# First attention of a vision transformer tower: the add of distances with scale -1 and a running minimum, exponentials with scale -1

## The chip, the cores and the metric

The kernel runs on the 8 cores of one Trainium2 chip. Each core works on 8 of the 64 images, alone: the cores exchange nothing. The time is device microseconds of the slowest core.

## The reference

A tower of depth one over 64 images of 3 x 224 x 224, all in fp32. Each image is cut into 196 patches, embedded to 192 features with a class token in front (197 tokens) and a position added. Then

```
h = h + attn(layernorm(h))        # 8 heads of 96, bias by distance between tokens
h = h + ffn(layernorm(h))         # 12 gated heads of 64, with norms of q and k

# attn, the part that the change touches:
logits = einsum('bhqd,bhkd->bhqk', q, k) * scale
logits = logits + pos_bias        # one value per head and clipped distance
attn   = softmax(logits, axis=-1)
out    = einsum(einsum(attn, v), w_o)
```

"First attention" below is this one; "second attention" is the gated one, whose logits have no bias by distance.

## The kernel before, in words

A core runs its 8 images one after the other in a pipeline: the first attention of an image overlaps the second attention of the one before. The 197 tokens lie as two tiles of 99 and 98 rows (`TILES`, `ROWS`). For each head n (`HEADS`, 64 of the first attention and 96 of the second in each core) the steps are:

1. `score` on PE (TensorE): q k^T for both row tiles into one of two PSUM banks `bank_s`. Before it writes, `bank_s_free` waits until the bank's last user was read.
2. `maxes` on VectorE (DVE). In the first attention, for each row tile: a fused instruction adds the distances `dist` (SBUF) to the scores (PSUM), writes the logits to `prob` (SBUF), and keeps their running maximum, which a second, short instruction (DVE_READ_ACCUMULATOR2) writes to `negmax`; then one `tensor_scalar` over 99 x 2 elements multiplies the two maxima by -1. In the second attention one `tensor_reduce` gives the negated maxima directly from PSUM.
3. `exps` on ScalarE (ACT): exp(x + negmax) per row tile, with the sum of the row in `psumr`. It waits for `s_max`.
4. `recip` on VectorE, `scale` on GpSimd (POOL): the reciprocal of the sums, times the exponentials.
5. `transpose_p` on PE, `pt_copy` on ScalarE, `mix` on PE, `ctx_copy` on ScalarE.

Each engine runs its steps in a fixed order. The order is that of a table of due times written into the kernel (`PE_ORDER`, `ACT_ORDER`, `DVE_ORDER`, `POOL_ORDER`, `SP_ORDER`, built by `in_order`); an engine waits in place until what a step needs is there. All `maxes` stand in `DVE_ORDER` in the order of n.

At the start of a core the setup runs beside the first image: weights are loaded in fp32 and split into a high and a low part (`w1_high`, `w2_high`, `w2_low`), and means are taken out of the columns of the second attention's weights (`head_means` on VectorE, L1813 and L1816; `centre` on POOL, L2117). The first attention of image 0 begins when the distances have been read back from DRAM. In its midst, ScalarE also runs `x_thirds` for image 1 (L1692, three copies that place a third of the pixels in other partitions), and PE the embedding `embed` of image 1 (L1366, 24 matmuls), which waits for these copies. Around there the orders read:

```
ACT:  pt_copy 1, pt_copy 2, exps 4, ctx_copy 1, pt_copy 3, ctx_copy 2, x_thirds(image 1), w2_high, exps 5
DVE:  recip 3, maxes 4, maxes 5, recip 4, maxes 6, maxes 7
POOL: scale 3, centre, scale 4, centre, scale 5
PE:   mix 1, transpose_p 3, mix 2, score 6, score 7, mix 3, transpose_p 4, embed(image 1)
```

Three semaphores matter: `s_max` counts heads whose negated maximum is there; `s_logit` counts heads of the first attention whose scores were read out of the bank; `s_exp` counts heads whose exponentials are done.

Of the kernel before, what the change touches and what calls it, by code (L numbers as in the profile page):

```python
# [14 lines left out]
ALU = mybir.AluOpType  # L15
# [13 lines left out]
SEQ = PATCHES + 1  # L29
# [10 lines left out]
TILES = 2  # L40
HALF = PATCHES // TILES
ROWS = HALF + 1
# [858 lines left out]
def placed(img, table, of):  # L901

    return {what: [PERIOD * img + at for at in of.get(img, {}).get(what, offsets)] for what, offsets in table.items()}


HEADS = [Head("a", img, h, at) for img in range(IMAGES) for h, at in enumerate(placed(img, {"a": A_AT}, A_AT_OF)["a"])]
# [56 lines left out]
    return HEADS[n - 1].unit + 1 if n else 0  # L963


def attention_heads_before(n):

    return sum(head.att for head in HEADS[:n])


class Steps:

    def __init__(self, sem):
# [10 lines left out]
def vit_kernel(nc, x, tok_w, tok_b, cls, pos, w_q, w_k, w_v, w_o, rel_emb, qkv_w, qkv_b,  # L984
# [3 lines left out]
    with ExitStack() as ctx:  # L988
        def sb(name, shape, dt=F32):
            return ctx.enter_context(nc.sbuf_tensor(name, shape, dt))  # L990
# [4 lines left out]
        def sem(name):  # L995
            return ctx.enter_context(nc.semaphore(name))
# [12 lines left out]
        dist = sb("dist", [DIST_ROWS, AH, ROWS + SEQ])  # L1009
# [23 lines left out]
        qkt_fourth = [sb(f"qkt_fourth{g}", [AD, 2, COLS]) for g in range(GROUPS)]  # L1033

        prob = [sb(f"prob{i}", [ROWS, TILES, COLS]) for i in range(4)]
        negmax = [sb(f"negmax{i}", [ROWS, 2 * TILES]) for i in range(4)]
        psumr = [sb(f"rowsum{i}", [ROWS, TILES]) for i in range(4)]
        rec = [sb(f"rec{i}", [ROWS, TILES]) for i in range(4)]

# [85 lines left out]
        s_v1 = [sem("s_v1_dve"), sem("s_v1_act")]  # L1125
        s_qkt = sem("s_qkt")
        s_score = sem("s_score")
        s_logit = sem("s_logit")
        s_max = sem("s_max")
        s_exp = sem("s_exp")  # L1130
        s_rec = sem("s_rec")
# [23 lines left out]
        def after(eng, sem_, value):  # L1155

            if value > 0:
                eng.wait_ge(sem_, value)

        def wtok_bank(n):  # L1160

            return (bank_t + bank_c + bank_s)[n]
# [172 lines left out]
        def _(pe):  # L1335
# [10 lines left out]
            for n in range(PW // 2):  # L1346
                for i in range(4):
                    w, half = 2 * n + i // 2, i % 2
                    cols = wtok_rows[:, half, :].rearrange("e (k w) -> e w k", w=PW)[:, w, :]
                    ins = nc.tensor.transpose(wtok_bank(n)[0:96, i * 96:(i + 1) * 96], cols, ident[0:96, 0:96])  # L1350
# [136 lines left out]
            def bank_s_free(n):  # L1487

                user = HEADS[n - BANKS_S] if n >= BANKS_S else None
                if user and user.att:  # L1490
                    pe.wait_ge(s_logit, attention_heads_before(user.n + 1))
                elif user:
                    pe.wait_ge(s_exp, user.n + 1)

            def score(n):

                head = HEADS[n]
                bank_s_free(n)
                if head.att:
                    h = head.i  # L1500
                    pe.wait_ge(s_qkt, ev(head.img, CHUNKS, chunk_of(h)))
                    turned_head = qkt_fourth[h // 4] if h % 4 == IN_GROUP else qkt[chunk_of(h) % 2]
                    q, k = turned_head[:, 0, :], turned_head[:, 1, :]
                    for r in range(TILES):
                        ins = nc.tensor.matmul(bank_s[n % BANKS_S][0:ROWS, r * COLS:(r + 1) * COLS],  # L1505
                                               q[:, TILE_AT[r]], k, start=True, stop=True)
                    ins.then_inc(s_score, 1)
                    return

                bank_s_free(n + 1)  # L1510
                pe.wait_ge(s_ft, ev(head.img, FH, head.i + 1))
                qk = turned_qk[head.i // 2 % 2]
                for r in range(TILES):
                    for a in range(2):
                        rows = slice(a * FD, (a + 1) * FD)
                        ins = nc.tensor.matmul(bank_s[(n + a) % BANKS_S][0:ROWS, r * COLS:(r + 1) * COLS],  # L1516
                                               qk[rows, 0, TILE_AT[r]], qk[rows, 1, :], start=True, stop=True)
                        if r == 1:
                            ins.then_inc(s_score, 1)
# [58 lines left out]
        def _(act):  # L1578
# [68 lines left out]
            def exps(n):  # L1647

                head = HEADS[n]
                act.wait_ge(s_max, n + 1)  # L1650
                if not head.att:
                    after(act, s_pt, n - 3)
                for r in range(TILES):
                    a = prob[n % 4][:, r, 0:SEQ] if head.att else bank_s[n % BANKS_S][0:ROWS, r * COLS:r * COLS + SEQ]
                    ins = nc.scalar.activation(prob[n % 4][:, r, 0:SEQ], a, ACT.Exp,  # L1655
                                               bias=negmax[n % 4][:, r:r + 1],
                                               accum_out=psumr[n % 4][:, r:r + 1])
                ins.then_inc(s_exp, 1)

# [75 lines left out]
        def _(dve):  # L1735
# [14 lines left out]
            for n in range(1, PW // 2, 2):  # L1750
# [4 lines left out]
                for third in range(3):  # L1755
                    rows = slice(third * TOK_THIRD, (third + 1) * TOK_THIRD)
                    ins = nc.vector.tensor_copy(wtok[2 * TOK_K:, third::3, :],
                                                wtok_bank(n)[rows, 0:2 * DIM].rearrange("k (w e) -> k w e", w=2))
# [208 lines left out]
            def maxes(n):  # L1967

                head = HEADS[n]
                dve.wait_ge(s_score, n + 1)  # L1970
                bank = bank_s[n % BANKS_S]
                nm = negmax[n % 4]
                if head.att:
                    if n == 0:
                        dve.wait_ge(s_dist, DIST_ROWS // SKEWED * 16)
                    after(dve, s_pt, n - 3)
                    dve.sem_inc(s_apart, 1)
                    for r in range(TILES):
                        ins = nc.vector.tensor_tensor_reduce(  # L1979
                            prob[n % 4][:, r, 0:SEQ], bank[0:ROWS, r * COLS:r * COLS + SEQ],  # L1980
                            dist[0:ROWS, head.i, (1 - r) * ROWS:(1 - r) * ROWS + SEQ], 1.0, -3.0e38, ALU.add, ALU.max,
                            nm[:, 2 + r:3 + r])
                    ins.then_inc(s_logit, 1)
                    dve.wait_ge(s_logit, attention_heads_before(n + 1))
                    nc.vector.tensor_scalar(nm[:, 0:TILES], nm[:, 2:4], -1.0, None, ALU.mult).then_inc(s_max, 1)  # L1985
                else:

                    after(dve, s_exp, n - 3)
                    nc.vector.tensor_reduce(nm[:, 0:TILES], bank[0:ROWS, 0:2 * COLS]  # L1989
                                            .rearrange("p (t k) -> p t k", t=TILES)[:, :, 0:SEQ],  # L1990
                                            AX.X, ALU.max, negate=True).then_inc(s_max, 1)
# [46 lines left out]
            for what, a, i in DVE_ORDER:  # L2038
                if what == "maxes":
                    maxes(a)  # L2040
                elif what == "recip":
                    recip(a)
# [127 lines left out]
```

## Time and profile before

| | us |
|---|---|
| median of 2 runs | 596.67 (595.85 to 597.49) |
| the profiled execution | 595.9 |
| its span on the slowest core (core 1) | 594.1 |
| spans of all cores | 591.3 to 594.1 |
| PE busy, core 1 | 557.9 (94%) |
| VectorE busy | 381.4 (64%) |
| ScalarE busy | 414.6 (70%) |
| POOL busy | 259.7 (44%) |

The span runs from the first to the last instruction of a core; the profiled time is that of the whole execution around it. Busy time of an engine is the time in which one of its instructions ran. PE's busy time counts matmuls at whatever clock they had. The clock column, PEclk, is the granted clock of PE as a share of full speed: 1.00 is 2.4 GHz and 0.50 is 1.2 GHz. In the chain of waits each piece is followed back to what released it. In the lists of instructions by time, a number in brackets is the idle time of the engine just before, with what ended it.

### The profile page before, as it was taken

The page shows a single profiled execution, that of the slowest core. Times are in us where ns is not written, and L with a number is a line of the kernel's source. Part 1 is how long each engine was busy: PE and PEld are TensorE (multiplying, and loading weights), DVE is VectorE, ACT ScalarE, POOL GpSimd, SP SyncE. Part 2 cuts the span into 40 slices and gives each one's busy share as a digit, 9 for nine tenths or more (in the row PEclk, how much of TensorE's full clock was granted, in tenths as well). Part 3 has the DMA queues.
Part 4 walks back from the last instruction along what each step waited for, and adds up shares of the span by engine and source line. Part 5 has one row for each costly group of instructions (what it writes and reads, how often), then busy time and mean ns, then how long its engine had stood idle before and what let it go on. Part 6 is the DMA issues. An engine that isn't in the chain of part 4 may idle for free.

```text
span 594.1 us, 12277 instructions; the slowest of 8 cores (591.3 to 594.1 us)
## 1 busy us (share of the span) xinstructions
PE 557.9 (94%) x3894; PEld 480.4 (81%) x3894; DVE 381.4 (64%) x1289; ACT 414.6 (70%) x1248; POOL 259.7 (44%) x240
## 2 busy tenths in 40 slices
PE   5867889999999999999999999999999999999687
PEld 5856878887898887987898778988898888977556
DVE  2636667875686557755785557676686668658641
ACT  3337736888678667788759767778768777875382
POOL 3015434743373337432563236333462348436341
PEclk9896899999999999999999899999999999999697
DMA  8799330030004000040004000030000000000000
GB/s 184 128 139 220 85 60 2 1 81 3 0 12 81 2 1 2 2 92 1 1 12 81 2 2 1 11 81 2 2 2 12 2 1 1 11 2 2 10 2 11
DMA packets 26721, 19.95 MB, mean 34 GB/s; under 512 B 10694, under 2 KB 26075, under 8 KB 26465
## 3 DMA queue, kind: packets, MB, share of 16 engines
q1 hardware_dynamic: 26657, 19.17, 16.4%
q8 instruction: 32, 0.52, 0.4%
q14 instruction: 32, 0.26, 0.2%
HBM read 17.75 MB, written 1.41 MB: 32 GB/s over the span
## 4 chain that ended last, share of the span: by engine, by line
PE 80%; ACT 6%; DVE 4%; POOL 3%; DMA 2%; issue 2%; SPq 2%; DVEq 0%; ACTq 0%
PE bank_q L1388 18%; PE bank_t L1527 9%; PE bank_q L1459 7%; PE bank_c L1542 7%; PE bank_s L1516 7%; PE bank_s L1505 6%; PE bank_q L1366 6%; PE bank_c L1553 6%; PE bank_q L1477 5%; PE bank_q L1395 5%; PE bank_q L1468 3%; ACT ximg L1692 2%; ACT prob L1655 2%; DMA ximg<-in_x 1%; DMA late<-in_L_ffn_wg_w 1%
## 5 line engine op out<-in xcount | busy, mean ns | idle before, releaser
L2108 POOL TENSOR_TENSOR prob<-prob,rec 99x394 f32<-99x394 f32 x160 | 145.2, 912 | 217.2 <-DVE rec L2003 136.0
L1664 ACT ACTIVATE probt<-bank_t 99x396 f32<-99x396 f32 x160 | 77.4, 499 | 31.6 <-PE bank_t L1527 26.9
L1655 ACT ACTIVATE prob<-bank_s,negmax 99x197 f32<-99x197 f32 x192 | 79.3, 426 | 19.3 <-DVE negmax L1989 16.8
L2102 POOL TENSOR_TENSOR ss<-ss,eps_pow 99x12 f32<-99x12 f32 x32 | 73.8, 2313 | 43.3 <-DVE ss L1900 43.0
L1527 PEld LDWEIGHTS bank_t<-ident,prob 99*99 99x99 f32 x640 | 74.1, 171 | 14.1 <-issue 7.4
L1527 PE MATMUL bank_t<-ident,prob 99*99 99x99 f32 x640 | 82.8, 259 | 2.2 <-POOL prob L2108 2.2
L1989 DVE TENSOR_REDUCE negmax<-bank_s 99x2 f32<-99x394 f32 x96 | 51.8, 564 | 31.3 <-PE bank_s L1516 28.5
L1655 ACT ACTIVATE prob<-prob,negmax 99x197 f32<-99x197 f32 x128 | 57.3, 451 | 11.6 <-DVE negmax L1985 10.1
L1979 DVE CUSTOM_DVE_ANT_0 prob<-bank_s,dist 99x197 f32<-99x197 f32 x128 | 41.4, 360 | 21.9 <-PE bank_s L1505 10.5
L1642 ACT ACTIVATE late<-bank_q,aff 128x198 f32<-128x198 f32 x96 | 44.4, 520 | 15.3 <-PE bank_q L1468 14.6
L1542 PE MATMUL bank_c<-probt,values 99*96 99x198 f32 (+1 forms) x256 | 53.9, 335 | 0.8 <-ACT probt L1664 0.7
L1388 PE MATMUL bank_q<-w_lo_a,xh 128*99 128x512 f32 (+2 forms) x112 | 48.5, 433 | 3.0 <-DVEq L1197 2.8
L1516 PE MATMUL bank_s<-late 64*99 64x198 f32 x384 | 46.0, 359 | 4.9 <-ACT prob L1655 3.1
L1366 PE MATMUL bank_q<-wtok,ximg 128*99 128x192 f32 (+1 forms) x192 | 39.4, 361 | 7.6 <-ACT ximg L1692 7.6
L1867 DVE TENSOR_TENSOR qk<-bank_q,bqk 99x512 f32<-99x512 f32 x48 | 33.1, 689 | 20.7 <-PE bank_q L1388 20.1
L1553 PE MATMUL bank_c<-probt,values 98*64 98x198 f32 (+1 forms) x384 | 44.2, 355 | 1.4 <-ACT probt L1664 1.4
L1366 PEld LDWEIGHTS bank_q<-wtok,ximg 128*99 128x99 f32 (+1 forms) x192 | 36.3, 260 | 10.1 <-issue 9.0
L1542 PEld LDWEIGHTS bank_c<-probt,values 99*96 99x96 f32 (+1 forms) x256 | 38.5, 164 | 5.0 <-issue 2.3
L1505 PE MATMUL bank_s<-qkt 96*99 96x198 f32 x192 | 41.5, 341 | 0.3 <-ACT prob L1655 0.2
L1388 PE MATMUL bank_q<-w_hi_a,xl 128*99 128x512 f32 (+2 forms) x112 | 41.0, 366 | 0.0
L1388 PE MATMUL bank_q<-w_lo_c,xh 128*99 128x512 f32 (+2 forms) x112 | 40.8, 365 | 0.0
L1388 PE MATMUL bank_q<-w_hi_c,xh 128*99 128x512 f32 (+2 forms) x112 | 40.8, 365 | 0.0
(143 smaller groups left out, 1268.6 us busy)
## 6 DMA issues: line engine op xcount, KB each, us to landing
ximg<-in_x SPq DMA_DIRECT2D x24, 196.0 KB, 4.1
ximg<-in_x SPq DMA_DIRECT2D x24, 189.0 KB, 4.9
qk<-in_L_ffn_qkv_w SPq DMA_DIRECT2D x1, 1152.0 KB, 11.6
dist<-dist_ext SPq DMA_DIRECT2D x7, 148.0 KB, 7.2
bqk<-in_L_ffn_qkv_b SPq DMA_DIRECT2D x1, 594.0 KB
out<-h1b SPq DMA_DIRECT2D x8, 74.2 KB
out<-h1b SPq DMA_DIRECT2D x8, 73.5 KB
dist<-in_L_tok_W SPq DMA_DIRECT2D x2, 288.0 KB, 3.8
```

Of the source, the lines that this page charges most:

```text
L1366: ins = nc.tensor.matmul(bank[0:KEYS[r], 0:DIM], cols, wtok[:, w, :], start=(w == 0), stop=(w == TOK_W - 1))
L1388: ins = nc.tensor.matmul(bank_out, a[:, TILE_AT[t]], b[:, cols], start=(i == 0), stop=(i == len(tt) - 1))
L1505: ins = nc.tensor.matmul(bank_s[n % BANKS_S][0:ROWS, r * COLS:(r + 1) * COLS], q[:, TILE_AT[r]], k, start=True, stop=True)
L1516: ins = nc.tensor.matmul(bank_s[(n + a) % BANKS_S][0:ROWS, r * COLS:(r + 1) * COLS], qk[rows, 0, TILE_AT[r]], qk[rows, 1, :], start=True, ...
L1527: ins = nc.tensor.transpose(bank_t[n % BANKS_T][0:ROWS, kt_ * COLS + r * ROWS:kt_ * COLS + (r + 1) * ROWS], prob[n % 4][:, r, TILE_AT[kt_] ...
L1542: ins = nc.tensor.matmul(context_of(head.unit, slice(0, AD)), v1[head.img % 2][0:keys, kt_, head.i * AD:(head.i + 1) * AD], probt[n % PROB ...
L1553: ins = nc.tensor.matmul(context_of(head.unit, slice(a * FD, (a + 1) * FD)), v2[head.img % 2][0:keys, kt_, f * FD:(f + 1) * FD], probt[(n ...
L1655: ins = nc.scalar.activation(prob[n % 4][:, r, 0:SEQ], a, ACT.Exp, bias=negmax[n % 4][:, r:r + 1], accum_out=psumr[n % 4][:, r:r + 1])
L1664: nc.scalar.activation(probt[n % PROBTS][:, :, :].rearrange("p a n -> p (a n)"), bank_t[n % BANKS_T][0:ROWS, 0:2 * COLS], ACT.Copy).then_i ...
L1989: nc.vector.tensor_reduce(nm[:, 0:TILES], bank[0:ROWS, 0:2 * COLS] .rearrange("p (t k) -> p t k", t=TILES)[:, :, 0:SEQ], AX.X, ALU.max, ne ...
L2102: nc.gpsimd.tensor_tensor(b, a, eps_pow[0:ROWS, 0:n], ALU.pow).then_inc(done, 1)
L2108: nc.gpsimd.tensor_tensor(pr, pr, rec[n % 4][:, :].unsqueeze(2).to_broadcast([ROWS, TILES, SEQ]), ALU.mult).then_inc(s_prob, 1)
```

## The change

The fused instruction gets scale -1, a start value of 3.0e38 and a minimum where it had scale 1, -3.0e38 and a maximum. So it writes minus the logits, and its accumulator is the minimum of those, which is minus the maximum of the logits: `negmax` is there without a further step. The `tensor_scalar` with -1 is gone, with the wait of VectorE on its own `s_logit` ahead of it, and `negmax` is two columns wide in place of four. The exponentials of the first attention read minus the logits and have scale -1, so they compute exp(-(-logit) + negmax). The semaphore `s_logit` is gone: `bank_s_free` waits for `s_max` when the bank's last user was a head of the first attention. Instructions in the second attention are the same; their exponential now has its scale of 1.0 written out.

```diff
@@ -963,11 +963,6 @@
     return HEADS[n - 1].unit + 1 if n else 0
 
 
-def attention_heads_before(n):
-
-    return sum(head.att for head in HEADS[:n])
-
-
 class Steps:
 
     def __init__(self, sem):
@@ -1033,7 +1028,7 @@
         qkt_fourth = [sb(f"qkt_fourth{g}", [AD, 2, COLS]) for g in range(GROUPS)]
 
         prob = [sb(f"prob{i}", [ROWS, TILES, COLS]) for i in range(4)]
-        negmax = [sb(f"negmax{i}", [ROWS, 2 * TILES]) for i in range(4)]
+        negmax = [sb(f"negmax{i}", [ROWS, TILES]) for i in range(4)]
         psumr = [sb(f"rowsum{i}", [ROWS, TILES]) for i in range(4)]
         rec = [sb(f"rec{i}", [ROWS, TILES]) for i in range(4)]
 
@@ -1125,7 +1120,6 @@
         s_v1 = [sem("s_v1_dve"), sem("s_v1_act")]
         s_qkt = sem("s_qkt")
         s_score = sem("s_score")
-        s_logit = sem("s_logit")
         s_max = sem("s_max")
         s_exp = sem("s_exp")
         s_rec = sem("s_rec")
@@ -1488,7 +1482,7 @@
 
                 user = HEADS[n - BANKS_S] if n >= BANKS_S else None
                 if user and user.att:
-                    pe.wait_ge(s_logit, attention_heads_before(user.n + 1))
+                    pe.wait_ge(s_max, user.n + 1)
                 elif user:
                     pe.wait_ge(s_exp, user.n + 1)
 
@@ -1654,6 +1648,7 @@
                     a = prob[n % 4][:, r, 0:SEQ] if head.att else bank_s[n % BANKS_S][0:ROWS, r * COLS:r * COLS + SEQ]
                     ins = nc.scalar.activation(prob[n % 4][:, r, 0:SEQ], a, ACT.Exp,
                                                bias=negmax[n % 4][:, r:r + 1],
+                                               scale=-1.0 if head.att else 1.0,
                                                accum_out=psumr[n % 4][:, r:r + 1])
                 ins.then_inc(s_exp, 1)
 
@@ -1975,14 +1970,13 @@
                         dve.wait_ge(s_dist, DIST_ROWS // SKEWED * 16)
                     after(dve, s_pt, n - 3)
                     dve.sem_inc(s_apart, 1)
+
                     for r in range(TILES):
                         ins = nc.vector.tensor_tensor_reduce(
                             prob[n % 4][:, r, 0:SEQ], bank[0:ROWS, r * COLS:r * COLS + SEQ],
-                            dist[0:ROWS, head.i, (1 - r) * ROWS:(1 - r) * ROWS + SEQ], 1.0, -3.0e38, ALU.add, ALU.max,
-                            nm[:, 2 + r:3 + r])
-                    ins.then_inc(s_logit, 1)
-                    dve.wait_ge(s_logit, attention_heads_before(n + 1))
-                    nc.vector.tensor_scalar(nm[:, 0:TILES], nm[:, 2:4], -1.0, None, ALU.mult).then_inc(s_max, 1)
+                            dist[0:ROWS, head.i, (1 - r) * ROWS:(1 - r) * ROWS + SEQ], -1.0, 3.0e38, ALU.add, ALU.min,
+                            nm[:, r:r + 1])
+                    ins.then_inc(s_max, 1)
                 else:
 
                     after(dve, s_exp, n - 3)
```

## Rows read from the trace of the kernel before

**Rows 1.** The page, part 1: busy time, share of the span, instructions.
```profile
PE 557.9 (94%) x3894; PEld 480.4 (81%) x3894; DVE 381.4 (64%) x1289; ACT 414.6 (70%) x1248; POOL 259.7 (44%) x240
```

**Rows 2.** Spans and granted clock, by core.
```profile
core 0: 592.4 us, clock 0.971
core 1: 594.1 us, clock 0.966
...
core 3: 592.8 us, clock 0.965
```

**Rows 3.** Stretches of core 1: PE, PEld, DVE, ACT, POOL busy, then PEclk.
```profile
66.00:68.00 2.00, 2.00 (x8) 1.79 (x7) 1.44 (x2) 2.00 (x8) 0.01 (x1) 0.50 0.00 0
350.00:400.00 50.00, 50.00 (x359) 44.90 (x358) 35.02 (x129) 37.39 (x119) 22.28 (x20) 1.00 0.12 28
```

**Rows 4.** VectorE: busy us, mean ns of one; then ns min/median/max.
```profile
L1985 DVE TENSOR_SCALAR negmax<-negmax 99x2 f32<-99x2 f32 x64 | 18.9, 295 | 2.2
...
L1979 DVE CUSTOM_DVE_ANT_0 prob<-bank_s,dist x128: 344/359/369, 45.8 to 508.2; 99x197 f32<-99x197 f32 x128
...
L1985 DVE TENSOR_SCALAR negmax<-negmax x64: 169/170/1826, 46.5 to 508.6; 99x2 f32<-99x2 f32 x64
...
L1999 DVE RECIPROCAL rec<-rowsum x64: 143/166/169, 50.1 to 511.6; 99x2 f32<-99x2 f32 x64
```

**Rows 5.** ScalarE lines of core 1 with and without a scale.
```profile
L1591 ACT ACTIVATE w_hi_a<-qk x3: 835/845/846, 20.3 to 29.3; 128x768 fp32r<-128x768 f32 x3
...
L1655 ACT ACTIVATE prob<-bank_s,negmax 99x197 f32<-99x197 f32 x192 | 79.3, 426 | 19.3 <-DVE negmax L1989 16.8 <-ACT late L1642 0.9 <-ACT qkt_fourth L1631 0.7
...
L1642 ACT ACTIVATE late<-bank_q,aff 128x198 f32<-128x198 f32 x96 | 44.4, 520 | 15.3 <-PE bank_q L1468 14.6 <-ACT qkt_fourth L1631 0.2 <-ACT late L1642 0.2
```

**Rows 6.** Chain that ended last, core 1, 43 to 80 us.
```profile
59.29 1.80 DVE negmax L1985
...
61.11 0.99 ACT prob L1655 x4
...
62.95 0.54 ACT ximg L1692
...
65.39 5.96 PE bank_q L1366 x24
```

**Rows 7.** Core 1 near 60 us: ACT, POOL, DVE, PE in turn.
```profile
58.67 0.89 ACT L1664 ACTIVATE probt<-bank_t 99x396 f32<-99x396 f32 x2
...
59.58 1.47 POOL L2117 TENSOR_TENSOR qk<-qk,setup_mean 128x768 f32<-128x768 f32 x1
...
60.99 0.35 DVE L1979 CUSTOM_DVE_ANT_0 prob<-bank_s,dist 99x197 f32<-99x197 f32 x1
...
60.32 0.83 PE L1542 MATMUL bank_c<-probt,values 99*96 99x198 f32 x4
...
63.51 0.51 PE L1527 MATMUL bank_t<-ident,prob 99*99 99x99 f32 x4
```

**Rows 8.** Core 0 ACT and PE, then core 3 PE, around the embedding.
```profile
61.92 0.89 ACT L1664 ACTIVATE probt<-bank_t 99x396 f32<-99x396 f32 x2
62.95 0.46 ACT L1655 ACTIVATE prob<-prob,negmax 99x197 f32<-99x197 f32 x1
...
67.26 4.41 PE L1366 MATMUL bank_q<-wtok,ximg 128*99 128x192 f32 x24 [0.49 <-ACT ximg L1692]
...
66.87 4.41 PE L1366 MATMUL bank_q<-wtok,ximg 128*99 128x192 f32 x24 [1.37 <-ACT ximg L1692]
```

**Rows 9.** PE of core 1, then of core 3, near 335 us.
```profile
335.17 1.44 PE L1516 MATMUL bank_s<-late 64*99 64x198 f32 x8 [1.37 <-ACT late L1642]
...
335.19 0.92 PE L1516 MATMUL bank_s<-late 64*99 64x198 f32 x8 [1.37 <-ACT late L1642]
```

**Rows 10.** Issue of the second image's loads; the page, part 6.
```profile
38.40 7.63 SPq L1219 DMA_DIRECT2D ximg<-in_x  x6
...
ximg<-in_x SPq DMA_DIRECT2D x24, 189.0 KB, 4.9
```

## Prediction

> **What bounds the kernel now.** I read the part of the page with the busy shares first: PE is busy for 557.9 us, 94% of the span, and no other engine is over 70% [rows 1]. The reader is to see that whatever this change saves on VectorE and ScalarE is saved on engines that are not the bound. The table by stretches says where PE leaves room: between 350 and 400 us it is busy for 50.00 of 50.00 us [rows 3], and so in most stretches between 80 and 550 us. The room lies in the start, where the first image's attention runs beside the last setup of weights, and in the tail behind 550 us, which has second-attention heads alone and is not touched.
>
> Third, the spans by core, since the time is that of the slowest: core 1 needs 594.1 us, core 3 592.8, core 0 592.4 [rows 2]. So whatever helps core 1 alone is worth no more than 1.3 us, until cores 3 and 0 set the end.
>
> Last, the chain that ended last. In core 1 it goes through one of the negations that are removed, and only at the start: at 59.29 us one takes 1.80 us, the exponentials follow at 61.11, the third-copies of the next image's pixels at 62.95, and the embedding matmuls at 65.39 [rows 6]. Behind 75 us no line of `maxes` for the first attention is on the chain.
>
> **The change, part by part.**
>
> *The negation goes (64 instructions).* Their busy time is 18.9 us at a mean of 295 ns, but the median of one is 170 ns: 64 x 0.170 = 10.9 us, so 8.0 us are instructions that stood still, the worst for 1826 ns [rows 4]. They stood still beside a POOL multiply or subtract that reads and writes SBUF: the one at 59.29 ends at 61.09, with POOL's subtract, 59.58 + 1.47 = 61.05 [rows 6, 7]. The question is whether that stall goes or is handed to the next VectorE instruction. Neither the fused add (344 to 369 ns over 128) nor the reciprocal (143 to 169 ns over 64) ever shows it [rows 4], and these two stand next in VectorE's order. So I take it as gone: VectorE loses 18.9 of its 381.4 us [rows 1, 4]. In most of the kernel this is worth nothing, since PE has no gap there [rows 3]; the matmuls hide it.
>
> The Trainium skill (SBUF — State Buffer, section "Who interferes with whom") has a rule for this: the shared port pair of VectorE and GpSimd is an exclusive lock, `tensor_scalar` can take it in a two-port mode, and an instruction with at most one SBUF input outside these modes never does. The fused add has one input in PSUM. By that rule the stall goes; were it that any VectorE instruction waits for POOL, the next one would inherit the 1.80 us and this step would give nothing. The trace agrees with the rule.
>
> *What the start gains in core 1.* Without the negation the minimum is there at about 59.29. ScalarE is busy with two copies until 58.67 + 0.89 = 59.56 [rows 7], so the exponentials start there, 1.55 us before 61.11 [rows 6]. Next late is PE: the second context copy needs the matmul that ends at 60.32 + 0.83 = 61.15 [rows 7]. With it the third-copies start at about 61.5 where they had 62.95 [rows 6], 1.45 us earlier, and the embedding, which follows 2.44 us behind them, at 63.95. PE's own work ends at 63.51 + 0.51 = 64.02 [rows 7], less the little that a matmul before it waited for ScalarE, so it is no later limit. That is 65.39 - 63.95 = 1.44 us, and the PE gap of 1.36 us all but closes. The pixels are no limit either: their loads are all issued by 38.40 + 7.63 = 46.03 us and land in some 5 us [rows 10].
>
> *The clock in that place.* Behind its gap core 1's embedding runs at 0.50 of the full clock (1.2 GHz) between 66 and 68 us [rows 3] and takes 5.96 us; in core 3 behind an equal gap of 1.37 us, and in core 0 behind 0.49 us, it takes 4.41 us at the full 2.4 GHz [rows 6, 8]. With the gap at some 0.1 us I expect no fall, and 5.96 - 4.41 = 1.55 us back in core 1, at least nothing if the fall comes anyway. I take 1.5. Core 1 then ends at 594.1 - 1.44 - 1.5 = 591.2 us.
>
> *The other cores.* Core 3 can gain no more than its gap, 1.37 us [rows 8], and I take some 1.1, because its copies and matmuls before the exponentials lie later against the negation: 592.8 - 1.1 = 591.7. Core 0 gains least: its two copies end at 61.92 + 0.89 = 62.81 and its exponentials start at 62.95, so they can move by 0.14 to 0.2 us; its gap of 0.49 us is the most [rows 8]. That gives 592.4 - 0.2 = 592.2, at best 591.9. So core 0 becomes the slowest and the span of the slowest falls from 594.1 to 592.1, by 2.0 us.
>
> *Minimum for maximum, with scale -1.* The trace has no such form. The nearest row is the same fused instruction with maximum, 359 ns, and its least is 344 [rows 4]; were it to need a separate pass for the sign, the nearest price is one more 170 ns instruction. Between -0.015 and +0.17 us each, four of them in the start's chain: -0.06 to +0.7 us. I take 0, the same instruction in shape and operands.
>
> *Exponentials with scale -1.* Also not shown. A copy with a scale other than one and two without lie within 11 ns of each other [rows 5]; the other end is a ScalarE instruction of nearly this size whose scale comes from a tile, 520 against 426 ns [rows 5], 0.09 us each. Four in the start's chain: 0 to 0.4 us, and 128 x 0.094 = 12 us on ScalarE in all, which has 180 us idle. A gain is excluded as far as a constant operand takes no work away. I take 0.
>
> *Semaphores.* The score matmul waits for `s_max` of its bank's last user in place of `s_logit`. Both come from the second fused add of that head, and the orders have the heads' `maxes` in sequence, so nothing waits longer. VectorE loses its wait on itself. With one answer: 0.
>
> **The rivals.**
>
> *Another wait takes the place, or the clock falls elsewhere: no change.* For it: core 1 and core 3 have the same gap of 1.37 us before the scores near 335 us, yet core 1's eight matmuls behind it take 1.44 us and core 3's 0.92 [rows 9]. That gap stays, at another moment. Each core that meets it with a fall loses about what core 1 lost at the embedding, 1.55 us. In core 3 that is 591.7 + 1.5 = 593.2, in core 0 592.2 + 1.5 = 593.7, 0.4 us under today's: 596.3 us. Against it: only some cores show such falls.
>
> *Slower.* The same mechanism in two places: core 0 or core 3, which have no fall today at the start, get one there, because their work arrives in another pattern, and one at the gap near 335 us as well. The place is core 0's embedding, the price 1.5 us and again 1.5: 592.2 + 3.0 = 595.2, 1.1 us over today's slowest, or 597.8 us. It decides as soon as both falls meet in one of these cores. Against it: core 0's embedding already stands behind a shorter gap than core 3's and neither fell [rows 8].
>
> *The new forms cost what their upper bounds say.* Then the start loses 0.7 + 0.4 = 1.1 us of its gain and PE hides the rest: 594.7 + 1.1 = 595.8. If the sign costs more than that on both engines in every head, ScalarE could come near the bound in stretches; past 600 us, with hardly a chance.
>
> *More than forecast.* No core meets a fall near 335 us, core 0 gains its whole 0.49 us, and a few of the small gaps of PE between 80 and 350 us shrink by 1 us in all: 594.7 - 0.3 - 1.0 = 593.4, and less with luck in the tail.
>
> **How the numbers follow.** The profiled execution took 595.9 us around a span of 594.1, so 1.8 us lie outside; with the slowest span at 592.1 it would take 593.9. The median of the two runs shown is 596.67, 0.8 above the profiled one, so the forecast is 596.67 - 2.0 = 594.7 us. Chances: the forecast 0.5, no change 0.22, more than forecast 0.15, slower 0.08, costly forms 0.05. The range from 592.6 to 597.2 holds all but the slower case and the ends of two others. About 2% (12 us) is what a measurement of this kernel can tell from no change; no case but a far end of the costly forms reaches it: same 0.98.
>
> **What the next profile would show.** No negation line; fused adds at about 359 ns and exponentials as long as now; the stalls of 1.6 to 1.8 us at no reciprocal and no fused add. In the chain near 60 us the fused adds followed at once by exponentials; an embedding that starts near 64 us in core 1 behind a gap of under 0.5 us and takes 4.4 us; core 0's start nearly unmoved, and a slowest core that is no longer core 1. Wrong would be: the gap stays at 1.3 us (another producer was behind it), a reciprocal or a multiply of POOL that takes the stall, the fall of the clock at an unchanged or a new place, or longer fused adds.

## The result, and the profile after

The changed kernel takes 595.59 us (median of 28 runs), the kernel before 597.88 us (median of 27 runs taken beside them). The ratio is 0.9969 [0.9962, 0.9976], which is 1.85 us less. The ratios and mean spans here are taken only from runs that no slower state of the chip disturbed, so a ratio is not the quotient of the two medians. A second measurement of the same kernel gave 0.9973 [0.9959, 0.9987]. The forecast was 594.7 us, in a range of 592.6 to 597.2, and no difference of 2%.

The profiled execution took 596.16 us. Its busy times, which answer to [rows 1], then its spans, which answer to [rows 2]:

```profile
PE 555.8 (94%) x3894; PEld 478.7 (81%) x3894; DVE 364.8 (61%) x1225; ACT 414.7 (70%) x1248; POOL 258.9 (44%) x240
```

```profile
core 0: 591.7 us, clock 0.968
core 1: 590.9 us, clock 0.968
...
core 3: 594.3 us, clock 0.960
```

VectorE has 64 instructions fewer and 16.6 us less; ScalarE and POOL are where they were. The slowest core is now core 3, at the lowest clock of all. One profile's slowest core says little: its span is 594.3 us where that of before was 594.1. So I compare means over the eight cores and over many runs. The mean span of the changed kernel is 592.01 us (standard error 0.07). For the kernel before, the runs beside these have no spans on record; in the runs beside the first four experiments they are 593.18 us in the mean (0.12), 1.17 us more. In the second measurement, where both are on record, the two stand 1.46 us apart (593.13 and 591.67).

The stretches of core 1 that answer to [rows 3] (busy PE, PEld, DVE, ACT, POOL, then PEclk): the stretch behind the start of the embedding, and the steady state.

```profile
65.00:67.00 2.00, 2.00 (x14) 2.00 (x13) 1.34 (x2) 2.00 (x8) 0.00 (x0) 1.00 0.76 159
350.00:400.00 50.00, 50.00 (x364) 45.04 (x363) 34.14 (x129) 37.19 (x121) 23.62 (x22) 1.00 0.12 28
```

The clock there is 1.00 where it was 0.50. The lists of VectorE and ScalarE in core 1 (ns min/median/max), to set beside [rows 4, 5]; the last line is that of the kernel before:

```profile
L1975 DVE CUSTOM_DVE_ANT_0 prob<-bank_s,dist x128: 336/359/368, 46.9 to 504.5; 99x197 f32<-99x197 f32 x128
...
L1993 DVE RECIPROCAL rec<-rowsum x64: 144/165/167, 50.6 to 507.9; 99x2 f32<-99x2 f32 x64
...
L1649 ACT ACTIVATE prob<-prob,negmax x128: 442/448/472, 49.5 to 507.3; 99x197 f32<-99x197 f32 x128
...
L1655 ACT ACTIVATE prob<-prob,negmax x128: 442/448/472, 49.1 to 511.0; 99x197 f32<-99x197 f32 x128
```

The new forms cost nothing: 359 ns in the median for the fused add and 448 for the exponential, as before. And neither successor of the negation took over its stall: no fused add is over 368 ns and no reciprocal over 167.

Now the place near 60 us in core 1, by engine: VectorE, POOL, ScalarE, then PE. It answers to [rows 6, 7].

```profile
59.18 0.36 DVE L1975 CUSTOM_DVE_ANT_0 prob<-bank_s,dist 99x197 f32<-99x197 f32 x1
59.47 0.08 DVE L1975 DVE_READ_ACCUMULATOR2_ANT negmax<- 99x1 f32 x1
...
59.88 1.47 POOL L2111 TENSOR_TENSOR qk<-qk,setup_mean 128x768 f32<-128x768 f32 x1
...
59.23 0.89 ACT L1659 ACTIVATE probt<-bank_t 99x396 f32<-99x396 f32 x2
60.01 0.46 ACT L1649 ACTIVATE prob<-prob,negmax 99x197 f32<-99x197 f32 x1
...
61.76 0.33 ACT L1673 ACTIVATE ctx<-bank_c 96x198 f32<-96x198 f32 x1 [0.16 <-PE bank_c L1536]
62.12 2.32 ACT L1687 ACTIVATE ximg<-ximg 32x392 f32<-32x392 f32 x3
...
62.90 0.84 PE L1536 MATMUL bank_c<-probt,values 99*96 99x198 f32 x4
63.58 0.51 PE L1521 MATMUL bank_t<-ident,prob 99*99 99x99 f32 x4
64.58 4.41 PE L1360 MATMUL bank_q<-wtok,ximg 128*99 128x192 f32 x24 [0.49 <-ACT ximg L1687]
```

The minimum of head 4 is there at 59.47 + 0.08 = 59.55, and its exponentials start at 60.01, back to back with the copies of ScalarE: they no longer wait for VectorE. The copies of pixels then wait for a context copy, and that for PE (the bracket of 0.16), so PE's own chain sets their start. The embedding begins behind a gap of 0.49 us. In the chain of waits of core 3, the slowest, no piece of VectorE is left in this place:

```profile
62.41 0.91 PE bank_c L1536 x4
...
63.67 0.69 PE bank_c L1536 x4
...
64.38 0.33 ACT ctx L1673
...
64.74 0.53 ACT ximg L1687
...
67.19 4.40 PE bank_q L1360 x24
```

The gap is 0.48 to 0.50 us in all eight cores, and the embedding takes 4.41 us in all. Before, six had a gap of 1.36 to 1.38 and three of these (1, 4, 7) took 5.96 or 5.97 us (cores 0 and 3 stand in [rows 8]).

How much earlier a core's embedding starts is another matter than its gap, and it differs much. Counted from the first transposes of probabilities, it started 13.62 to 13.66 us behind them in all eight cores before; after, 12.24 to 13.75. The stretch from the one to the other, in cores 4 and 0 before, in cores 4 and 7 after, and in core 5 of a later kernel that has the change and a fill near 335 us (PEclk is the third number from the end):

```profile
52.07:65.70 13.63, 11.53 (x66) 10.14 (x67) 11.23 (x37) 9.69 (x29) 6.19 (x6) 0.86 0.79 184
53.60:67.26 13.66, 12.61 (x66) 11.61 (x67) 10.14 (x37) 9.72 (x29) 6.18 (x6) 0.75 0.72 181
...
51.85:64.09 12.24, 11.19 (x66) 10.32 (x67) 6.74 (x27) 9.63 (x29) 6.15 (x6) 0.85 0.95 207
52.10:65.85 13.75, 12.71 (x67) 11.67 (x67) 6.83 (x27) 9.64 (x29) 6.18 (x6) 0.75 0.74 176
...
54.87:65.67 10.80, 9.76 (x67) 8.79 (x67) 6.74 (x27) 9.64 (x29) 6.15 (x6) 1.00 0.81 193
```

Before, the stretch takes the same time at 0.86 and at 0.75 of the clock: at 0.86 the stalled negation sets it, and at 0.75 PE's own matmuls would need about as long (13.57 us in core 0 after). After, it takes 10.80, 12.24 and 13.75 us at 1.00, 0.85 and 0.75: PE's own matmuls set it. So the earlier start is worth 1.4 us in core 4 and nothing in core 7, though the gap shrank from 1.38 us to 0.49 and 0.48 in both.

Near 335 us, where [rows 9] stands, here are core 0, then core 3:

```profile
335.09 0.92 PE L1510 MATMUL bank_s<-late 64*99 64x198 f32 x8 [1.37 <-ACT late L1636]
...
335.58 1.57 PE L1510 MATMUL bank_s<-late 64*99 64x198 f32 x8 [1.39 <-ACT late L1636]
```

Cores 3, 5 and 6 now meet the fall of the clock there; before they were 1, 4 and 7. Each loses 1.5 us to it (216.1 us from here to 550 us, against 214.6 in the other five). In this profile core 3 is the slowest because it starts its embedding last and meets this fall too.

The time by stages, mean over the cores of one profile each:

| stage | before | after | change |
|---|---|---|---|
| first transposes of probabilities (core 1: 51.77, after 52.25) to start of embedding | 13.64 | 12.83 | -0.8 |
| fall of the clock behind the embedding's gap (3 of 8 cores, 1.40 each) | 0.53 | 0 | -0.53 |
| next embedding to 232 us | 124.20 | 124.07 | -0.13 |
| 335 us to 550 us, cores without a fall | 214.77 | 214.58 | -0.19 |
| tail behind 550 us | 42.38 | 42.78 | +0.4 |

They add up to -1.25, near the -1.17 of the spans. Why the tail is 0.4 us longer was not found.

### The profile page after: what moved, and what is told of

Same layout as the page of the kernel before. It is cut to its first block, busy times and chain, and to the rows that moved or that the text cites. A ratio compares the mean times of both kernels' runs of the same rounds, so it can differ in the third digit from the quotient of the medians.

```text
span 594.3 us, 12213 instructions; the slowest of 8 cores (590.2 to 594.3 us)
## 1 busy us (share of the span) xinstructions
PE 555.8 (94%) x3894; PEld 478.7 (81%) x3894; DVE 364.8 (61%) x1225; ACT 414.7 (70%) x1248; POOL 258.9 (44%) x240
## 4 chain that ended last, share of the span: by engine, by line
PE 81%; ACT 6%; DVE 3%; DMA 3%; POOL 3%; issue 2%; SPq 2%; DVEq 0%; ACTq 0%
PE bank_q L1382 18%; PE bank_t L1521 9%; PE bank_q L1453 8%; PE bank_c L1536 7%; PE bank_s L1499 7%; PE bank_s L1510 7%; PE bank_q L1360 6%; PE bank_c L1547 6%; PE bank_q L1471 5%; PE bank_q L1389 5%; PE bank_q L1462 3%; ACT ximg L1687 2%; ACT prob L1649 2%; DMA ximg<-in_x 2%; DMA late<-in_L_ffn_wg_w 1%
## 5 line engine op out<-in xcount | busy, mean ns | idle before, releaser
L1649 ACT ACTIVATE prob<-bank_s,negmax 99x197 f32<-99x197 f32 x192 | 79.5, 426 | 19.0 <-DVE negmax L1983 16.6
L1499 PE MATMUL bank_s<-qkt 96*99 96x198 f32 x192 | 41.5, 341 | 0.3 <-ACT prob L1649 0.2
L1622 ACT ACTIVATE qkt<-bank_q 96x396 f32<-96x396 f32 x48 | 23.7, 494 | 24.9 <-PE bank_q L1453 24.0
```

## The experiments

Every ratio is to the kernel before, run beside it on the same chip; the last four kernels are edits of the changed one. "Mean span" is the change of the mean of the eight cores' spans against the kernel before; with the noise of both sides it is good to 0.2 to 0.5 us (95%). It is -1.17 and, in the second measurement, -1.46 for the changed kernel. "Start" is the time from the first transposes to the embedding, mean and range over the cores of one profile: 13.64 before, 12.83 (12.24 to 13.75) after the change. The added matmuls and the added VectorE instruction of some kernels write what nobody reads and leave every result as it is. The theory: what costs is that head 4's exponentials wait for a negation that stands still beside POOL. The rivals: the 18.9 us of VectorE time as such; small waits spread over the later images; the form of the fused instruction.

| kernel | ratio [95%] | mean span | start, us | gap before embedding | cores with a fall there / near 335 us |
|---|---|---|---|---|---|
| negation kept in image 0 | 1.0000 [0.9990, 1.0011] | -0.28 | 13.64 (13.63 to 13.65) | 1.2 to 1.39, one 0.52 | 1 / 1 |
| kept in images 1 to 7 | 0.9997 [0.9984, 1.0010] | -0.53 | 12.90 (12.42 to 13.65) | 0.49 | 0 / 1 |
| kept in head 4 alone | 0.9994 [0.9979, 1.0009] | -0.61 | 13.45 (13.43 to 13.46) | 0.55 to 1.39 | 2 / 1 |
| all negations as tensor_reduce | 0.9978 [0.9967, 0.9988] | -1.10 | 12.91 (12.31 to 13.72) | 0.48 to 0.51 | 0 / 3 |
| the change again | 0.9973 [0.9959, 0.9987] | -1.46 | 12.81 (12.20 to 13.75) | 0.48 to 0.51 | 0 / 0 |
| before, subtract of POOL moved | 0.9996 [0.9985, 1.0007] | -0.39 | 12.75 (12.29 to 13.76) | 0.49 to 0.51 | 0 / 1 |
| before, matmuls in the gap | 0.9983 [0.9974, 0.9993] | -0.79 | 13.66 (13.65 to 13.68) | filled | 0 / 0 |
| change, fills at 335 us and in the tail (first try) | 0.9982 [0.9967, 0.9996] | -1.25 | 12.91 (12.21 to 13.73) | 0.49 | 0 / 0 |
| change, fills at 335 us | 0.9969 [0.9956, 0.9983] | -1.31 | 12.63 (10.80 to 13.72) | 0.49 | 0 / 0 |
| change, fills at 335 us and in the tail | 0.9934 [0.9909, 0.9958] | -2.9 | 12.90 (12.33 to 13.70) | 0.49 | 0 / 0 |
| change, unread instruction in the negation's place | 0.9963 [0.9948, 0.9978] | -1.29 | 13.01 (12.22 to 13.72) | 0.47 to 0.52 | 0 / 4 |

The column of starts parts the kernels without any noise of totals. Where head 4's exponentials wait for a negation that stands still, all eight cores agree to 0.04 us, at 13.43 us or more; wherever they don't, the cores spread over 1.2 us and more, as in the changed kernel.

**Part of the negations kept.** Three kernels with the same edit and another test for `negated`: `head.img == 0`, `head.img > 0`, `head.n == 4`.

```diff
+def negated(head):
+    return head.att and (head.img == 0)
...
+                            1.0 if old else -1.0, -3.0e38 if old else 3.0e38, ALU.add, ALU.max if old else ALU.min,
+                            nm[:, 2 + r:3 + r] if old else nm[:, r:r + 1])
+                    if not old:
+                        ins.then_inc(s_max, 1)
+                        return
```

In image 0 alone:

> The old form (maximum, then the negation as an instruction of its own) in the 8 first-attention heads of image 0 alone, the new form in the other 56. Theory (the gain lies in the start, where one negation that stands still beside POOL delays ScalarE's pixel copies and with them the second image's embedding): the whole gain is lost, ratio to the kernel before 0.999 to 1.001, the gap of PE before the embedding is again 1.37 us in some cores. Rival (the gain is 64 instructions less on VectorE, spread over all images): only an eighth is lost, ratio 0.9973.

Eight of the 64 negations bring the whole time back: ratio 1.0000, and a start of 13.64 us as before. Core 1's negation of head 4 takes 1.79 us again and its embedding starts behind 1.38 us:

```profile
62.41 1.79 DVE L1998 TENSOR_SCALAR negmax<-negmax 99x2 f32<-99x2 f32 x1
...
68.52 4.41 PE L1371 MATMUL bank_q<-wtok,ximg 128*99 128x192 f32 x24 [1.38 <-ACT ximg L1700]
```

In the other images:

> The reverse: the negation is kept in the 56 heads of images 1 to 7, and gone in the 8 of image 0. Theory (all of the gain lies in the start): ratio 0.997, as with the whole change, and gaps of 0.49 us before the embedding in all cores. Rival (spread over all images): ratio 0.9996, seven eighths of the gain lost.

The start is that of the changed kernel in every core (gap 0.49, no fall), as the theory has it. The total isn't: 0.9997, where the theory wanted the gain of the changed kernel, 0.997. It is the number that the rival gave (0.9996), so by totals alone this experiment speaks against the theory. The middle is longer: 32.28 us from the attention's output to the next embedding against 32.02, 124.31 against 124.07, 214.93 against 214.58, 0.85 us in all, and the tail 43.1 against 42.8. The first of these has a place: the gap before the second embedding is 1.52 us where it is 1.26. The others I could not lay to a named wait. A kernel with all 64 negations has a shorter middle (214.77) than this one with 56 of them, and the kernel with eight of them has 214.95 there. So the middle doesn't follow the number of negations, and why these two mixed kernels are slow in it stays open. What tells against the rival are two kernels further down: one keeps 64 instructions there, one adds 64 that nobody reads, and both have the gain.

In head 4 alone:

> The negation is kept in one head of a core alone, head 4 of image 0, whose negation took 1.80 us in the chain; the other 63 have the new form. Theory (this one instruction holds the gain): ratio 0.999 to 1.0005, the stall of 1.6 to 1.8 us is there and the gap before the embedding is 1.37 us where PE's clock came up early. Rival (several of the first image's negations together, or all 64): ratio 0.997 to 0.998.

The gap is back in five cores and partly in three, and two cores meet a fall (5.97 and 5.95 us). ScalarE says how one instruction does this, core 1:

```profile
61.22 1.79 DVE L1998 TENSOR_SCALAR negmax<-negmax 99x2 f32<-99x2 f32 x1
...
63.04 0.46 ACT L1662 ACTIVATE prob<-prob,negmax 99x197 f32<-99x197 f32 x1 [1.09 <-DVE negmax L1998]
```

One negation of 64 brings the start back to 13.45 us in every core, 0.62 of the 0.81 us that the change gains there. It takes away about half of the gain in mean span (-0.61 for -1.17), and the ratio is no longer clearly below 1.

**The negation, but as an instruction that doesn't stand still.**

```diff
-                    nc.vector.tensor_scalar(nm[:, 0:TILES], nm[:, 2:4], -1.0, None, ALU.mult).then_inc(s_max, 1)
+                    nc.vector.tensor_reduce(nm[:, 0:TILES], nm[:, 2:4].unsqueeze(2), AX.X, ALU.max,
+                                            negate=True).then_inc(s_max, 1)
```

> All 64 negations stay, with their waits and the old fused form, but each is a tensor_reduce over one element with a negated result instead of a tensor_scalar. Theory (the stall beside POOL is what costs, not the 0.17 us of the instruction): no instance over 0.25 us, ratio 0.997 to 0.998, the gap before the embedding 0.5 us. Rival (the instruction and its place between the add and the exponential cost): ratio 0.9995 to 1.0005.

The reduce takes the maximum over one element and negates it. All 64 are there, with `s_logit` and scale 1 as before; core 0, the list of them, then head 4 beside POOL:

```profile
L1985 DVE TENSOR_REDUCE negmax<-negmax x64: 153/155/156, 47.8 to 506.4; 99x2 f32<-99x2 f32 x64
...
60.17 0.15 DVE L1985 TENSOR_REDUCE negmax<-negmax 99x2 f32<-99x2 f32 x1
...
59.66 0.84 POOL L2109 TENSOR_TENSOR prob<-prob,rec 99x394 f32<-99x394 f32 x1 [1.87 <-DVE rec L2000]
60.46 1.47 POOL L2118 TENSOR_TENSOR qk<-qk,setup_mean 128x768 f32<-128x768 f32 x1
```

None takes over 156 ns, with POOL at work beside it. The gap is 0.5 us in every core, no embedding falls, and the mean span is down by 1.10 of the 1.17 us. So the form of the fused instruction and 64 small instructions are worth next to nothing (64 x 0.155 = 9.9 us of VectorE time stay); the stall is what is bought off. The middle is as before the change (124.17, 214.76), so the 0.3 us that the change gains there don't come with the stall. Beside the row stands a rule of the Trainium skill (SBUF — State Buffer, "Who interferes with whom"): on this chip `tensor_reduce` never contends with GpSimd, while `tensor_scalar` can take the shared ports. The traces agree: at most 156 ns for the one here, 1.79 to 1.80 us for the other in the same place before.

**The change again**, unchanged, beside the next two kernels:

> The changed kernel itself, beside the kernels of this call on one chip. Both theories: ratio to the kernel before 0.997 (0.996 to 0.998).

0.9973 and a mean span of -1.46 us. The mean spans of this one kernel, 592.01 and 591.67 us, differ by 0.3 us between two measurements; smaller differences between kernels of different measurements say nothing.

**The wait taken away by order.** POOL's second subtract is due behind `scale` 4, not ahead of it.

```diff
-    "centre": [-84.806, -58.068, 4.752, 5.814, 10.02, 14.001],
+    "centre": [-84.806, -58.068, 5.9, 5.901, 10.02, 14.001],
```

> The kernel before with all its negations, but POOL's subtract of L2117 that ran from 59.58 to 61.05 us is put behind the next head's multiply in POOL's order. Theory (the negation of head 4 stood still because POOL held what it needs): its 1.80 us fall to 0.2 to 0.5, the exponentials of head 4 start over 1 us earlier, the gap before the embedding falls to about 0.5 us, ratio 0.998. Rival (the stall has another cause): the negation is as long as before and the ratio 1.000.

The negation of head 4 shrinks to 0.36 us. It still starts inside POOL's multiply and ends with it, 60.02 + 0.84 = 60.86; in the kernel before, the subtract followed the multiply at once and held it for 1.47 us more. Core 0, VectorE then POOL, and what ScalarE does later; the last line is the multiply of core 1 before, ahead of the subtract in [rows 7]:

```profile
60.53 0.36 DVE L1985 TENSOR_SCALAR negmax<-negmax 99x2 f32<-99x2 f32 x1
...
60.02 0.84 POOL L2108 TENSOR_TENSOR prob<-prob,rec 99x394 f32<-99x394 f32 x1 [1.87 <-DVE rec L1999]
62.20 0.84 POOL L2108 TENSOR_TENSOR prob<-prob,rec 99x394 f32<-99x394 f32 x1 [1.33 <-DVE rec L1999]
63.00 2.90 POOL L2117 TENSOR_TENSOR qk<-qk,setup_mean 128x768 f32<-128x768 f32 x2
...
65.93 1.17 ACT L1599 ACTIVATE w_hi_a<-qk 128x1159 fp32r<-128x1159 f32 x1 [0.64 <-POOL qk L2117]
...
58.78 0.84 POOL L2108 TENSOR_TENSOR prob<-prob,rec 99x394 f32<-99x394 f32 x1 [1.87 <-DVE rec L1999]
```

The embedding starts behind 0.5 us in all cores, and no core falls there. But the ratio is 0.9996: the two subtracts now run one after the other, the weight's high part waits for them, and the stage from embedding to attention output takes 10.17 to 10.42 us where it took 9.64; the next takes 32.18 for 31.98. That gives back 0.83 us of the 0.89 that the start gains (13.64 to 12.75) and the 0.53 of the falls. The expected 0.998 was missed by this; the move takes the stall away and costs elsewhere.

**Only the clock.** Kernel before, five matmuls of the identity with itself (ten entries in the profile) ahead of the embedding of image 1.

```diff
+            def fill_wait(bank, n):
+                for _ in range(n):
+                    nc.tensor.matmul(bank[:, 0:128], ident[:, :], ident[:, :], start=True, stop=True)
...
+                        if img == 1:
+                            fill_wait(bank, 5)
```

> The kernel before with five matmuls of the identity put into PE's gap before the second image's embedding, into the bank that the embedding is going to fill. They move no data that is used. Theory (a part of the gain, about 0.5 us in the mean over the cores, is the clock that no longer falls behind this gap; the rest, 0.8 us, is the earlier start): the embedding takes 4.4 us in all cores, starts no earlier, mean span of the cores 0.4 to 0.6 us less than before, ratio 0.9985 to 0.9995. Rival (the clock plays no part): 1.000 or a little over.

Core 1, VectorE then PE:

```profile
59.96 1.79 DVE L1992 TENSOR_SCALAR negmax<-negmax 99x2 f32<-99x2 f32 x1
...
64.54 1.30 PE L1346 MATMUL bank_q<-ident 128*128 128x128 f32 x10
66.09 4.41 PE L1371 MATMUL bank_q<-wtok,ximg 128*99 128x192 f32 x24 [0.25 <-ACT ximg L1699]
```

The stall and the late start stay, and the fall of the clock is gone in all cores. The mean span falls by 0.79 us; what is left to the changed kernel's 1.46 us, measured beside it, is 0.67 us, and the only other difference found between the two is the earlier start (13.66 to 12.81, 0.85 us). Before had 3 falls of 1.40 us, 0.53 us a core. This kernel won 0.26 us more; that none of its cores fell near 335 us in the profile may be the reason, and wasn't tried.

**VectorE time alone.** The changed kernel, with a `tensor_scalar` on constants where the negation was.

```diff
+                    nc.vector.tensor_scalar(spare[n % 4][:, :], eps_pow[0:ROWS, 0:TILES], -1.0, None, ALU.mult)
```

> The changed kernel with one tensor_scalar of 99 x 2 elements behind each head's fused adds, on constants, whose result nobody reads. Theory (the negation cost because the exponentials waited for it): the instruction stands still beside POOL as before, up to 1.8 us, but the exponentials of head 4 start at once, so most of the gain stays, ratio 0.997 to 0.9985. Rival (what costs is that VectorE itself is held up for the work behind it): 0.9995 to 1.0005.

Core 0, VectorE's instructions around head 4, then ScalarE and PE:

```profile
58.58 0.08 DVE L1976 DVE_READ_ACCUMULATOR2_ANT negmax<- 99x1 f32 x1
58.58 1.91 DVE L1981 TENSOR_SCALAR spare<-eps_pow 99x2 f32<-99x2 f32 x1
...
59.31 0.46 ACT L1650 ACTIVATE prob<-prob,negmax 99x197 f32<-99x197 f32 x1
...
63.90 4.41 PE L1361 MATMUL bank_q<-wtok,ximg 128*99 128x192 f32 x24 [0.51 <-ACT ximg L1688]
```

The instruction stands still for 1.91 us, a little longer than any negation of the kernel before (1.88 at most), and VectorE is held by it. But nothing waits for its output: the exponentials start 1.18 us before it ends, the gap is 0.51 us, and the ratio is 0.9963, the whole gain. In this kernel VectorE time is free at this place; only latency into ScalarE is paid for.

**The gap near 335 us and the tail.** These start from the changed kernel. `fill_wait` issues matmuls of the identity into a bank that is free at the time. The first try had two groups of them behind the wait for a free bank of scores:

```diff
+FILLED = {(3, 8): 5, (7, 0): 1, (7, 2): 6, (7, 10): 6}
```

> The changed kernel with matmuls of the identity in PE's longer gaps outside the start: 5 before the scores near 335 us, and in the tail 9 before the first transposes of the last image's second attention, 1, 6 and 6 before three of its scores and 4 before one of its transposes of probabilities. Theory (a fall of the clock behind a gap costs 1.5 us near 335 us in some cores and runs through half of the tail in all): no fall near 335 us, PE's mean clock over 0.98, 3 to 5 us off, ratio to the kernel before 0.989 to 0.993. Rival (the clock falls there for another reason than idleness, or the tail is bound by ScalarE and VectorE): 0.997 as the changed kernel, or more where the added matmuls delay PE.

It gave no more than the change alone, though its cores show clocks of 0.971 to 0.985. Core 5's tail shows what went against it: the fill itself waits for the bank's last reader, and then stands, at half clock, between that reader and the scores that need the bank.

```profile
558.54 2.90 PE L1341 MATMUL bank_s<-ident 128*128 128x128 f32 x12 [2.36 <-ACT prob L1660]
561.37 1.65 PE L1519 MATMUL bank_s<-late 64*99 64x198 f32 x8
```

The fill at 335 us alone (`FILLED = {(3, 8): 5}`):

> The changed kernel with five matmuls of the identity in the gap before the scores near 335 us, and nowhere else. Theory (the fall of the clock behind this gap costs 1.5 us in the cores that meet it, and the slowest core is mostly one of them): no fall there in any core, these scores take 0.92 us everywhere, ratio to the kernel before 0.995 to 0.9965, half a microsecond to one better than the changed kernel. Rival (the slowest core is made by the start and the tail): 0.997 as the changed kernel.

All eight cores run from there to 550 us without a fall (core 3 below), yet the ratio is that of the change, 0.9969. The expected further half microsecond isn't seen (the interval, 0.9956 to 0.9983, could still hold it): with the fall gone the cores' tails are 42.1 to 43.7 us, mean 43.1 where the change has 42.8.

```profile
333.40 1.35 PE L1341 MATMUL bank_s<-ident 128*128 128x128 f32 x10 [0.18 <-ACT prob L1656]
334.68 0.92 PE L1517 MATMUL bank_s<-late 64*99 64x198 f32 x8
```

And with fills in the tail: 9 ahead of the last image's first transposes, 6 and 6 ahead of the wait for a bank of scores, into a bank of transposes that is free, and 4 ahead of one transpose of probabilities.

```diff
+FILLED_T = {("f", 7, 2): (0, 6), ("f", 7, 10): (8, 6)}
...
+                    if img == LAST and j == 0:
+                        fill_wait(bank, 9)
...
+                if count:
+                    t = HEAD["f", LAST, at].n
+                    after(pe, s_pte, t + 1 - BANKS_T)
+                    fill_wait(bank_t[t % BANKS_T], count)
```

> As the one before, and in the tail nine such matmuls before the first transposes, six before each of two scores, now put ahead of the wait for a free score bank and into a bank of the transposes, and four before one transpose of probabilities. Theory (the earlier version of this lost in the tail because two of its three groups of matmuls stood behind the wait that makes the gap): mean clock over 0.98 and 1 to 3 us less than the one before, ratio 0.990 to 0.994. Rival (the tail is bound by ScalarE, VectorE and POOL, and PE's clock matters little there): as the one before, or up to 1 us more.

This is the best version: 593.86 us, ratio 0.9934 [0.9909, 0.9958], from four runs only. The tail takes 40.9 to 41.5 us in all cores, and the mean clock is 0.977 to 0.983, a little short of what was expected. The tail's first stretch, of core 3 in the changed kernel and then in this one:

```profile
546.00:564.00 18.00, 13.07 (x67) 10.30 (x66) 13.30 (x42) 6.00 (x19) 8.07 (x5) 0.73 0.03 9
```

```profile
546.00:564.00 18.00, 14.93 (x116) 12.65 (x116) 14.01 (x45) 8.36 (x29) 7.85 (x6) 1.00 0.04 10
```

## Why the prediction was right, and where it was not

*The result.* 1.85 us were gained where 2.0 were forecast, and the reason given, a stall in one place at the start and the clock behind it, is the one that the runs show. Not every step held, and that the size came out so near is partly luck.

*The negation goes and its stall is not handed on*: shown. No fused add or reciprocal is longer, the reduce keeps the instruction and has the gain, and the unread `tensor_scalar` stands still for 1.91 us in the same place. The size was a little off: 16.6 us less VectorE time for 18.9, with 1.1 us more in one multiply, L1902, a mean of 1926 ns where it had 1856. It is worth nothing either way.

*Core 1 starts 1.44 us earlier, core 3 some 1.1, core 0 some 0.2*: shown, each somewhat too large. Counted from the same first transposes, the embedding of core 1 starts 12.33 us behind them where it was 13.62, core 3's 12.70 for 13.63, core 0's 13.57 for 13.66: 1.29, 0.93 and 0.09 us. *The gap all but closes*: it didn't. The step that failed is PE's own work as a limit at 64.02 us, "less the little that a matmul before it waited for ScalarE". ScalarE's copies of transposes stand at 58.67 before and 59.23 after, and from there PE's last transposes ended 5.35 us later before (64.02) and 4.86 us later after (63.58 + 0.51). So PE's work moved forward by 0.49 us, and that is the gap that is left. The sum also read PE's work from one profile, as if a core always took the same: counted from the first transposes, PE's work lets the embedding start after 12.24 us in one core and 13.75 in another, by the clock that PE has there, and this bound decides what each core gains.

*The clock fall goes, worth 1.5 us in core 1*: shown, at 1.40 us by the stage. No embedding of any core is over 4.41 us, and the fills in the kernel before, which leave the stall and take away the gap, have the same.

*Core 0 gains least and becomes the slowest, the span falls to 592.1*: wrong as a statement on cores. It treated the cores' clocks and starts in one profile as theirs. Core 0 did gain least of the three, and its gap was 0.49 us before and after. It gained least because its clock was low for much of this stage (0.75 of full speed in the mean), and that goes with the execution, not with the core: in the two profiles of the changed kernel core 0 has a start of 13.57 and 13.27 us, core 4 of 12.24 and 13.75, core 7 of 13.75 and 12.78. The slowest core in the profile was 3, at 594.3 us, which started late and met the fall near 335 us. The number of falls there was 3 before, 3 after and 0 in the second profile of the same kernel, so the rival's mechanism (a fall in another core) was real, and in these profiles it took away no more than it had before. That the sum of 2.0 us came out near 1.85 rests on this partly by chance: the mean over cores moved by 1.17 to 1.46 us.

*The steady state gains nothing*: nearly. 0.13 and 0.19 us are gained in two stages, and about as much is lost in the tail. No wait was found that accounts for either.

*The new forms cost nothing*: shown, 359 for 359 ns in the fused add. The exponentials with scale -1 have 442/448/472 ns (min/median/max in core 1), those of the kernel before exactly the same.

## What to carry to other kernels

A tiny VectorE instruction between a producer and ScalarE is priced by its latency at its worst place, not by its busy time: look at the maximum in the list of its durations and at what POOL does then. Fold it into its neighbour, or give it a form that doesn't stand still; the `tensor_reduce` had nearly all of the gain. Judge such a change by the stage that it touches, between two marks in the same core: the start column told these kernels apart where totals of eight cores hardly did. When a stall closes a gap of PE, count the clock behind the gap too, and where a gap remains, put idle matmuls in it, but never behind the wait that ends it.

## What the runs showed of the hardware beyond that

- The same gap costs some cores and not others. Behind 1.36 to 1.39 us before the embedding the clock fell in three cores of six in one profile, one of five and two of four in others. Where it fell, the stage took 1.40 us longer.
- A `tensor_scalar` of 99 x 2 whose inputs are constants stood still for 1.91 us, where it usually takes 0.165. So the stall needs no data that VectorE and POOL share; POOL was at work beside it, as beside the negations.
- Matmuls that nobody reads, placed in the tail, gave about as much as the change itself (mean span -2.9 us, where the fill at 335 us alone has -1.3), with a clock of 1.00 in the first 18 us of the tail where it was 0.73.
- An instruction of VectorE that stands still can outlast several of POOL: before, the negation began inside one multiply (58.78 to 59.62) and waited for the subtract behind it as well, to 61.05. With the subtract moved away it ended with the multiply.
- With the stall gone, the start hangs on the clock: 10.80 us at 1.00 in the one core that had it, 12.24 at 0.85, 13.75 at 0.75. What would bring the clock up there earlier was not tried.
